# Eight-core attention and mixture-of-experts layer: preparation products moved to the head, centring from raw_o, keys ahead of two query tiles

## The chip, the cores and the metric

One Trainium2 chip, all 8 cores. Each core runs the same program on its own half of one of four sequences. The metric is the device time of the slowest core in microseconds (us): a program is as fast as its last core. The engines of a core are TensorE (PE, matmul), VectorE (DVE), ScalarE (ACT), GpSimd (POOL) and SyncE (SP, which here issues all transfers). Each runs its own program in order; semaphores tie them together.

## What is computed

A layer in two steps, each on a layer-normed input with a residual. The step that the change touches is the first:

```
x: (4, 1024, 256)
z = layernorm(x)
q = z @ Wq.T + bq ; k = z @ Wk.T + bk ; v = z @ Wv.T + bv     # 16 heads of 16 channels
q = softmax(q, over a head's channels) ; k = softmax(k, over the tokens)
state = k^T v per head ; out = q @ state
out = (out - mean(out)) * rsqrt(var(out) + eps) * ln_g + ln_b
x = x + out @ Wo.T + bo
x = x + routed_and_shared_experts(layernorm(x))               # 4 chosen of 16 experts, and a shared one
```

The mean of `out` is taken out ahead of time: with G = diag(ln_g) Wo.T, `(out - mean) G` is `out (G - column mean of G)`. So the weights G are *centred* (the mean of each column subtracted), and the constant row `ln_b @ Wo.T + bo` is added with the residual. The two sums over channels that this needs are the **preparation products**.

## The kernel before

Each core holds its own 512 tokens (tiles 0 to 3 of 128) and the other half of its sequence (tiles 4 to 7), as the softmax over keys runs over all 1024 tokens. Products are taken in fp32r with an operand split in a high and a low part (`_hi`, `_lo`), three products each: ACT makes a high part by a copy, POOL (weights) or DVE (activations) the low part by a subtraction.

The order on each engine is written out by hand, one list of calls per engine. What matters here, by engine:

- **SP** (lines 243 to 253) issues x of the own half, the identity, raw_k, the other half of x in two parts, raw_q, columns (biases and gains by channel, with the gate's weights), rows, masks, raw_o, raw_v, and then the weights of the experts.
- **PE** starts with warming products of ones (`warm`, line 298: 14, then 4 behind the wait for x, then 5 behind the wait for its variance), whose results nobody reads. Then come `x_turn_pair(0)` and `(1)` (transposes of own tiles, line 306), the six key products of own tiles (`key_pair`, line 326), `query(0)` (tiles 0 and 1, line 356), `x_turn(1)` (transposes of tiles 4 to 7, line 315), `query(1)` (tiles 2 and 3), `key()` (keys of half 1, line 338), `prepare_wo()` (lines 379 and 381), `e_turn` (transposes of the key exponentials, 391), `x_by_e` (x times exponentials, 399), `q_turn` (transposes of the softmaxed queries, 424), `state_sum` (412), and the rest.
- **ACT** makes the high parts: raw_k (790), own x (`x_high_pair`, 691), raw_q (794), then the logarithm and the exponential of the second layer-norm group (`ln_root("x2")`, 661 and 663), x of half 1 (`x_high`, 698), the two scalings of raw_o into `o_gain` (802), the key exponentials (704) and the query exponential (812).
- **DVE** makes statistics and normalisation, low parts (`x_low`, 927), the greatest key and query (`key_top`, `q_max`, 948), the query bias (`q_bias`, 942), `centre_wo` (962, 964), the low part of the gate (1153).
- **POOL** makes the low parts of the weights (1203 for raw_k and raw_q), `o_bias` (1227), the subtraction and the scaling of the query softmax (1236, 1241), and `x_const` (1243).

PE waits in `prepare_wo` for the scaled `o_gain` of ACT and `o_bias` of POOL; `q_turn` waits for the queries (`q_soft`) and also for the centring. The products write PSUM bank 2, which is also the first bank of `x_turn(1)` and, later, of `q_turn`.

Of the kernel before, what the change touches and what calls it, by code (L numbers as in the profile page):

```python
# [21 lines left out]
P = 128  # L22
# [26 lines left out]
def layer_kernel(nc, x, weights, rows, columns, identity, masks, out):  # L49
# [16 lines left out]
    with ExitStack() as ctx:  # L66
# [25 lines left out]
        o_bias = sb("o_bias", [P, KC, P])  # L92
# [57 lines left out]
        PREP_BANK = 2  # L150
        E_BANK = ((4, 6), (5, 7))
# [31 lines left out]
        gain_done, bias_done, prep_full = sem("gain_done"), sem("bias_done"), sem("prep_full")  # L183
        centred, row_done, const_done = sem("centred"), sem("row_done"), sem("const_done")
# [55 lines left out]
        def _(sp):  # L240
            own = x[0:TOK, :].rearrange("(p t) c -> p t c", t=OWN)
            other = x[TOK:SEQ, :].rearrange("(p t) c -> p t c", t=OWN)
            sp.dma_start(x_tok[:, 0:OWN, :], own).then_inc(x_in[0], 16)
            sp.dma_start(ident_c[:], identity).then_inc(ident_in, 16)
# [4 lines left out]
            sp.dma_start(col_c[:], columns).then_inc(columns_in, 16)  # L249
            sp.dma_start(row_c[:], rows.partition_broadcast(P)).then_inc(rows_in, 16)  # L250
            sp.dma_start(mask_c[:], masks).then_inc(mask_in, 16)
            sp.dma_start(raw_o[:].rearrange("p k c -> p (k c)"), weights[:, 3 * PIECE:4 * PIECE]).then_inc(o_in, 16)
# [41 lines left out]
        def _(pe):  # L294
# [15 lines left out]
            def x_turn(h):  # L310
                for c in range(KC):
                    for t in range(OWN):
                        if c == 0:
                            pe.wait_ge(*xn_ready(h * OWN + t))
                        mm = pe.transpose(bank[:, XT_BANK[h][c], t * P:(t + 1) * P],
                                          xn[:, h * OWN + t, c * P:(c + 1) * P], ident)
                    mm.then_inc(xT_full, 1)
# [43 lines left out]
            def query(j):  # L361
                if j == 0:

                    pe.wait_ge(xT_lo_done, KC)
                    pe.wait_ge(q_w_hi, 1)
                    pe.wait_ge(q_w_lo, 1)
                for t in (2 * j, 2 * j + 1):
                    mm = tokens_by_weights(bank[:, Q_BANK[j], (t % 2) * C:(t % 2 + 1) * C], xT_hi, xT_lo, t, Q_W,
                                           t % 2 == 0)
                mm.then_inc(q_full, 1)  # L370

            def prepare_wo():

                pe.wait_ge(ones_set, 1)
                pe.wait_ge(gain_done, KC)
                pe.wait_ge(bias_done, KC)
                pe.wait_ge(xT_lo_done, 2 * KC)
                for k in range(KC):
                    pe.matmul(bank[:, PREP_BANK, 0:C], ones_c[:], o_gain[:, k, :], start=k == 0, stop=k == KC - 1)
                for k in range(KC):  # L380
                    mm = pe.matmul(bank[:, PREP_BANK, C:2 * C], o_bias[:, k, :], raw_o[:, k, :],
                                   start=k == 0, stop=k == KC - 1)
                mm.then_inc(prep_full, 1)
# [32 lines left out]
            def q_turn():  # L416
# [3 lines left out]
                pe.wait_ge(centred, KC)  # L420
                pe.wait_ge(row_done, 1)
# [157 lines left out]
            warm(4, 7)  # L579
            pe.wait_ge(var_ready, LN_ORDER["x0"] + 1)  # L580
            warm(5, 7)
# [11 lines left out]
            query(0)  # L593
            x_turn(1)
            query(1)
            key()
            prepare_wo()
# [4 lines left out]
            x_by_e(1, 0)  # L602
            q_turn()
            state_sum(0)
# [49 lines left out]
        def _(act):  # L654
# [136 lines left out]
            for j in range(2):  # L791
                x_high_pair(j)
            act.wait_ge(q_in, 16)
            a.activation(w_hi[:, Q_W:Q_W + PIECE], raw_q[:], ACT.Copy).then_inc(q_w_hi, 1)
            ln_root("x2")
# [3 lines left out]
            act.wait_ge(o_in, 16)  # L799
            act.wait_ge(columns_in, 16)  # L800
            for k in range(KC):
                a.activation(o_gain[:, k, :], raw_o[:, k, :], ACT.Identity, scale=ln_g[:, k:k + 1]).then_inc(
                    gain_done, 1)
# [50 lines left out]
        def _(dve):  # L854
# [103 lines left out]
            def centre_wo():  # L958

                dve.wait_ge(prep_full, 1)  # L960
                for k in range(KC):
                    v.tensor_tensor(o_gain[:, k, :], o_gain[:, k, :], bank[:, PREP_BANK, 0:C],
                                    ALU.subtract).then_inc(centred, 1)
                v.tensor_tensor(o_row[:], bank[:, PREP_BANK, C:2 * C], b_o, ALU.add).then_inc(row_done, 1)

# [167 lines left out]
            for c in range(KC):  # L1133
                key_top(0, c)
            x_low(1)
            dve.wait_ge(columns_in, 16)
            dve.wait_ge(rows_in, 16)
            q_bias(0)
            q_max(0)
            for c in range(KC):  # L1140
                then(key_top(1, c))
                key_shift(c)
# [3 lines left out]
            centre_wo()  # L1146
            q_total()
            for c in range(KC):
                key_sum(c)
            e_out(1)  # L1150

            dve.wait_ge(gate_hi, 1)
            v.tensor_tensor(gate_parts[:, :, 1, :], gate_w, gate_parts[:, :, 0, :].bitcast(F32),
                            ALU.subtract).then_inc(gate_lo, 1)
# [43 lines left out]
        def _(pool):  # L1198
# [22 lines left out]
            pool.wait_ge(columns_in, 16)  # L1221
            pool.wait_ge(rows_in, 16)
            pool.wait_ge(ones_set, 1)
            pool.wait_ge(xn_dve, 6)
            for k in range(KC):

                g.tensor_scalar(o_bias[:, k, :], ones_c[:], ln_b[:, k:k + 1], float(C), ALU.mult,
                                ALU.mult).then_inc(bias_done, 1)
# [11 lines left out]
            for j in range(2):  # L1240
                g.tensor_tensor(heads(j), heads(j), of_heads(q_sum[:, 1, :], j), ALU.mult).then_inc(q_soft, 1)
            pool.wait_ge(row_done, 1)
# [63 lines left out]
```

## Time and profile before

| | us |
|---|---|
| median of 3 runs | 107.55 (107.42 to 107.97) |
| the profiled execution: time | 107.43 |
| the profiled execution: span of its slowest core (core 1) | 105.6 |
| spans of the eight cores | 104.6 to 105.6 |
| PE busy | 101.1 |
| DVE busy | 76.3 |
| ACT busy | 51.6 |
| POOL busy | 36.5 |

Times in rows are microseconds from the start of the span of the core that is named; without a name it is core 1. Busy time of PE counts from a matmul's start to a modelled end, and matmuls overlap, so PE's busy time alone doesn't show how tightly its program is packed; the chain of work and the starts in the timeline do. A matmul of fp32 operands is executed as two instructions, so the counts of rows for ones, identity and the preparation products differ from the calls.

### The profile page before, as it was taken

Reading aid. Unit: us, or ns where it says so; the run is one execution under the profiler, and the core shown is the slowest. Engines: PE = TensorE matmul, PEld = TensorE weight load, DVE = VectorE, ACT = ScalarE, POOL = GpSimd, SP = SyncE. Lnnn points to the kernel's source line nnn. Section 1 sums busy time; section 2 is a strip of 40 time slices with the busy share of each in tenths; the row PEclk is TensorE's granted clock in tenths of the full one; section 3 lists DMA queues with packets and bytes.
Section 4 is the critical chain, followed back from the end, with each engine's and each line's share of the span. In section 5 each row is a group of like instructions: output and inputs, shape, how many; then the busy total and the mean of one; then the engine's idle time right before and its main releaser. Section 6 shows DMA issues by size and latency. Waiting matters only on the chain.

```text
span 105.6 us, 1753 instructions; the slowest of 8 cores (104.6 to 105.6 us)
## 1 busy us (share of the span) xinstructions
PE 101.1 (96%) x606; PEld 89.9 (85%) x606; DVE 76.3 (72%) x198; ACT 51.6 (49%) x113; POOL 36.5 (35%) x35
## 2 busy tenths in 40 slices
PE   6998999999999999999999999999999999999990
PEld 6997999879999899899988888888888888888880
DVE  0079988897936788942786279959999777777481
ACT  4017439669563557646982948445646411111100
POOL 0003542379794400029100185763667500000000
PEclk9999999999999999999999999999999999999999
DMA  1999999101501400003620095999438000000005
GB/s 51 230 278 241 245 350 340 74 0 16 183 6 26 175 0 0 0 0 76 212 115 0 12 230 149 316 295 313 195 50 341 6 0 0 0 6 0 0 0 199
DMA packets 4216, 12.50 MB, mean 118 GB/s; under 512 B 608, under 2 KB 1120, under 8 KB 3824
## 3 DMA queue, kind: packets, MB, share of 16 engines
q1 hardware_dynamic: 4208, 12.39, 38.9%
q8 instruction: 5, 0.08, 0.3%
q14 instruction: 3, 0.02, 0.1%
HBM read 11.83 MB, written 0.56 MB: 117 GB/s over the span
## 4 chain that ended last, share of the span: by engine, by line
PE 90%; DVE 4%; ACT 3%; issue 1%; DVEq 0%
PE bank L524 26%; PE bank L560 23%; PE bank L298 8%; PE bank L399 7%; PE bank L326 3%; PE bank L356 3%; PE bank L571 3%; PE bank L338 3%; PE bank L446 2%; PE bank L458 2%; PE bank L484 2%; PE bank L391 1%; PE bank L412 1%; PE bank L438 1%; ACT xe L674 1%; PE bank L511 1%
## 5 line engine op out<-in xcount | busy, mean ns | idle before, releaser
L1208 POOL TENSOR_TENSOR w_lo<-raw_f,w_hi 128x512 fp32r<-128x512 f32 x20 | 25.7, 1291 | 32.5 <-ACT w_hi L720 19.9
L756 ACT ACTIVATE xT_hi<-bank 128x512 fp32r<-128x512 f32 x20 | 12.0, 600 | 21.6 <-DVE bank L1107 21.5
L1114 DVE TENSOR_TENSOR xT_lo<-bank,xT_hi 128x512 fp32r<-128x512 f32 x20 | 13.6, 682 | 3.4 <-ACT xT_hi L756 3.3
L524 PE MATMUL bank<-f_hi,w_hi 128*128 128x512 f32 (+1 forms) x48 | 13.7, 366 | 0.0
L524 PE MATMUL bank<-f_lo,w_hi 128*128 128x512 f32 (+1 forms) x48 | 13.2, 357 | 0.2 <-DVE f_lo L1029 0.2
L524 PE MATMUL bank<-f_hi,w_lo 128*128 128x512 f32 (+1 forms) x48 | 13.1, 354 | 0.0
L720 ACT ACTIVATE w_hi<-raw_f 128x512 fp32r<-128x512 f32 x20 | 12.2, 626 | 0.0
L298 PE MATMUL bank<-ones_c 128*128 128x128 f32 x66 | 11.0, 338 | 1.1 <-DVE eps_c L1118 1.1
L1107 DVE SCALAR_TENSOR_TENSOR bank<-bank,e_chan 128x512 f32<-128x512 f32 x16 | 11.2, 699 | 0.5
L298 PEld LDWEIGHTS bank<-ones_c 128*128 128x128 f32 x66 | 10.6, 252 | 1.1 <-DVE eps_c L1118 1.1
L560 PE MATMUL bank<-xT_hi,w_hi 128*128 128x512 f32 x36 | 11.1, 389 | 0.0
L560 PE MATMUL bank<-xT_hi,w_lo 128*128 128x512 f32 x36 | 11.1, 389 | 0.0
L560 PE MATMUL bank<-xT_lo,w_hi 128*128 128x512 f32 x36 | 11.1, 389 | 0.0
L524 PEld LDWEIGHTS bank<-f_lo,w_hi 128*128 128x128 f32 x48 | 8.5, 188 | 1.6 <-DVE f_lo L1029 0.4
L524 PEld LDWEIGHTS bank<-f_hi,w_lo 128*128 128x128 f32 x48 | 8.5, 188 | 1.3
L524 PEld LDWEIGHTS bank<-f_hi,w_hi 128*128 128x128 f32 x48 | 8.4, 189 | 1.2
L1103 DVE SCALAR_TENSOR_TENSOR e_chan<-bank,e_tok 128x512 f32<-128x512 f32 x8 | 5.5, 688 | 4.0 <-PE bank L524 2.8
L399 PE MATMUL bank<-e_tok,xn 128*128 128x128 f32 x64 | 7.7, 277 | 0.2 <-ACT e_tok L709 0.2
L560 PEld LDWEIGHTS bank<-xT_hi,w_lo 128*128 128x128 f32 x36 | 6.8, 188 | 1.4
L560 PEld LDWEIGHTS bank<-xT_hi,w_hi 128*128 128x128 f32 x36 | 6.8, 188 | 1.4
L560 PEld LDWEIGHTS bank<-xT_lo,w_hi 128*128 128x128 f32 x36 | 6.8, 188 | 1.4
L399 PEld LDWEIGHTS bank<-e_tok,xn 128*128 128x128 f32 x64 | 7.4, 192 | 0.5 <-ACT e_tok L709 0.5
(170 smaller groups left out, 172.3 us busy)
## 6 DMA issues: line engine op xcount, KB each, us to landing
raw_f<-weights SPq DMA_DIRECT2D x10, 512.0 KB, 7.6
e_tok<-g_dram SPq DMA_DIRECT2D x2, 1024.0 KB, 6.6
xn<-g_dram SPq DMA_DIRECT2D x1, 1024.0 KB, 9.1
x_tok<-x SPq DMA_DIRECT2D x1, 512.0 KB, 4.3
x_tok<-x SPq DMA_DIRECT2D x2, 256.0 KB, 6.0
xn<-g_dram SPq DMA_DIRECT2D x1, 512.0 KB, 5.2
row_c<-rows SPq DMA_DIRECT2D x1, 392.0 KB, 8.0
raw_k<-weights SPq DMA_DIRECT2D x1, 256.0 KB, 5.6
```

The source lines that it names most:

```text
L298: pe.matmul(bank[:, at, 0:P], ones_c[:], ones_c[:], start=True, stop=True)
L326: mm = pe.matmul(bank[:, K_BANK[0][c], tokens], w[:, at:at + P], a[:, k, tokens], start=j == 0 and w is w_hi and a is xT_hi and k == 0, st ...
L338: mm = pe.matmul(bank[:, K_BANK[1][c], :], w[:, at:at + P], a[:, k, TOK:2 * TOK], start=first, stop=last)
L399: mm = pe.matmul(bank[:, XE_BANK[c][k], c * P:(c + 1) * P], xn[:, t, k * P:(k + 1) * P], e_tok[:, t, c * P:(c + 1) * P], start=t == 0, sto ...
L524: mm = pe.matmul(bank[:, HID_BANKS[j % len(HID_BANKS)], tokens], w[:, at:at + P], a[:, k, tokens], start=n == 0, stop=n == 3 * KC - 1)
L560: mm = pe.matmul(bank[:, DOWN_BANKS[c], :], w[:, col:col + P], part[:, j % HB, :], start=j == 0 and n == 0, stop=j == CH - LATE - 1 and n ...
L720: a.activation(w_hi[:, f_columns(j)], f_raw(j), ACT.Copy).then_inc(f_w_hi, 1)
L756: a.activation(y_hi[:, j % HB, :], y, ACT.Copy).then_inc(y_hi_done, 1)
L1103: v.scalar_tensor_tensor(out=u[:, j % HB, :], in0=hid, scalar=0.0, in1=g_of(e), op0=ALU.max, op1=ALU.mult).then_inc(weighed, 1)
L1107: v.scalar_tensor_tensor(out=bank[:, Y_BANKS[j % YR], :], in0=hid, scalar=0.0, in1=u[:, j % HB, :], op0=ALU.max, op1=ALU.mult).then_inc(ro ...
L1114: v.tensor_tensor(y_lo[:, j % HB, :], bank[:, Y_BANKS[j % YR], :], y_hi[:, j % HB, :].bitcast(F32), ALU.subtract).then_inc(y_lo_done, 1)
L1208: g.tensor_tensor(w_lo[:, f_columns(j)], f_raw(j), w_hi[:, f_columns(j)].bitcast(F32), ALU.subtract).then_inc(f_w_lo, 1)
```

## The change

- `prepare_wo` now takes its operands straight: the columns `ln_g` and `ln_b`, broadcast to 128 columns, against raw_o. It needs no scaled copy, so ACT's two scalings and POOL's two `o_bias` products go. It stands on PE behind 14 + 2 warming products and ahead of the last one (before: 14 + 4 + 5), and waits for columns and raw_o, which SP now issues second and third.
- ACT copies both results out of PSUM (`prep`, in the buffer `xe`) behind `x_high_pair`, and ahead of `ln_root("x2")` and raw_q's high part, which change places. `x_turn(1)` waits for these copies.
- DVE centres in one pass per half, from raw_o, ln_g and prep, behind `key_top(0)`; the row with the bias is a step of its own (`bias_row`) between the two key maxima, and `q_max(0)` comes after them; `e_out(1)` moves ahead of `key_sum`; the low part of the gate goes to POOL, behind the scaling of the queries.
- PE's order: keys of half 1 ahead of query tiles 2 and 3; `state_sum(0)` ahead of `q_turn`.

```diff
@@ SP
             sp.dma_start(x_tok[:, 0:OWN, :], own).then_inc(x_in[0], 16)
+            sp.dma_start(col_c[:], columns).then_inc(columns_in, 16)
+            sp.dma_start(raw_o[:].rearrange("p k c -> p (k c)"), weights[:, 3 * PIECE:4 * PIECE]).then_inc(o_in, 16)
             sp.dma_start(ident_c[:], identity).then_inc(ident_in, 16)
...
-            sp.dma_start(col_c[:], columns).then_inc(columns_in, 16)
...
-            sp.dma_start(raw_o[:].rearrange("p k c -> p (k c)"), weights[:, 3 * PIECE:4 * PIECE]).then_inc(o_in, 16)
@@ PE
             def x_turn(h):
+                pe.wait_ge(prep_out, 2)
...
             def prepare_wo():
-                pe.wait_ge(ones_set, 1)
-                pe.wait_ge(gain_done, KC)
-                pe.wait_ge(bias_done, KC)
-                pe.wait_ge(xT_lo_done, 2 * KC)
-                for k in range(KC):
-                    pe.matmul(bank[:, PREP_BANK, 0:C], ones_c[:], o_gain[:, k, :], start=k == 0, stop=k == KC - 1)
-                for k in range(KC):
-                    mm = pe.matmul(bank[:, PREP_BANK, C:2 * C], o_bias[:, k, :], raw_o[:, k, :],
-                                   start=k == 0, stop=k == KC - 1)
+                pe.wait_ge(columns_in, 16)
+                pe.wait_ge(o_in, 16)
+                for part, column in enumerate((ln_g, ln_b)):
+                    for k in range(KC):
+                        mm = pe.matmul(bank[:, PREP_BANK, part * C:(part + 1) * C],
+                                       column[:, k:k + 1].broadcast_to([P, P]), raw_o[:, k, :],
+                                       start=k == 0, stop=k == KC - 1)
                 mm.then_inc(prep_full, 1)
...
             def q_turn():
-                pe.wait_ge(centred, KC)
-                pe.wait_ge(row_done, 1)
...
             pe.wait_ge(x_in[0], 16)
-            warm(4, 7)
+            warm(2, 7)
+            prepare_wo()
             pe.wait_ge(var_ready, LN_ORDER["x0"] + 1)
-            warm(5, 7)
+            warm(1, 7)
...
-            query(0)
+            query((0, 1))
             x_turn(1)
-            query(1)
             key()
-            prepare_wo()
+            query((2, 3))
...
             x_by_e(1, 0)
+            state_sum(0)
             q_turn()
-            state_sum(0)
             x_by_e(1, 1)
@@ ACT
             for j in range(2):
                 x_high_pair(j)
+            act.wait_ge(prep_full, 1)
+            a.activation(prep[:, 0:C], bank[:, PREP_BANK, 0:C], ACT.Copy, scale=1.0 / C).then_inc(prep_out, 1)
+            a.activation(prep[:, C:2 * C], bank[:, PREP_BANK, C:2 * C], ACT.Copy).then_inc(prep_out, 1)
+            ln_root("x2")
             act.wait_ge(q_in, 16)
             a.activation(w_hi[:, Q_W:Q_W + PIECE], raw_q[:], ACT.Copy).then_inc(q_w_hi, 1)
-            ln_root("x2")
...
-            act.wait_ge(o_in, 16)
-            for k in range(KC):
-                a.activation(o_gain[:, k, :], raw_o[:, k, :], ACT.Identity, scale=ln_g[:, k:k + 1]).then_inc(
-                    gain_done, 1)
@@ DVE
             def centre_wo():
-                dve.wait_ge(prep_full, 1)
+                dve.wait_ge(prep_out, 2)
+                dve.wait_ge(o_in, 16)
                 for k in range(KC):
-                    v.tensor_tensor(o_gain[:, k, :], o_gain[:, k, :], bank[:, PREP_BANK, 0:C],
-                                    ALU.subtract).then_inc(centred, 1)
-                v.tensor_tensor(o_row[:], bank[:, PREP_BANK, C:2 * C], b_o, ALU.add).then_inc(row_done, 1)
+                    v.scalar_tensor_tensor(out=o_gain[:, k, :], in0=raw_o[:, k, :], scalar=ln_g[:, k:k + 1],
+                                           in1=prep[:, 0:C], op0=ALU.mult, op1=ALU.subtract)
+            def bias_row():
+                v.tensor_tensor(o_row[:], prep[:, C:2 * C], b_o, ALU.add).then_inc(row_done, 1)
...
             for c in range(KC):
                 key_top(0, c)
+            dve.wait_ge(columns_in, 16)
+            centre_wo()
             x_low(1)
-            dve.wait_ge(columns_in, 16)
             dve.wait_ge(rows_in, 16)
             q_bias(0)
+            then(key_top(1, 0))
+            key_shift(0)
+            bias_row()
+            then(key_top(1, 1))
+            key_shift(1)
             q_max(0)
-            for c in range(KC):
-                then(key_top(1, c))
-                key_shift(c)
             q_bias(1)
             q_max(1)
             e_out(0)
-            centre_wo()
             q_total()
+            e_out(1)
             for c in range(KC):
                 key_sum(c)
-            e_out(1)
-            dve.wait_ge(gate_hi, 1)
-            v.tensor_tensor(gate_parts[:, :, 1, :], gate_w, gate_parts[:, :, 0, :].bitcast(F32),
-                            ALU.subtract).then_inc(gate_lo, 1)
@@ POOL
-            for k in range(KC):
-                g.tensor_scalar(o_bias[:, k, :], ones_c[:], ln_b[:, k:k + 1], float(C), ALU.mult,
-                                ALU.mult).then_inc(bias_done, 1)
...
                 g.tensor_tensor(heads(j), heads(j), of_heads(q_sum[:, 1, :], j), ALU.mult).then_inc(q_soft, 1)
+            pool.wait_ge(gate_hi, 1)
+            g.tensor_tensor(gate_parts[:, :, 1, :], gate_w, gate_parts[:, :, 0, :].bitcast(F32),
+                            ALU.subtract).then_inc(gate_lo, 1)
```

## Rows read from the trace of the kernel before

**Rows 1.** The chain that ended last: start us, us, what (pieces of it)
```profile
1.05 8.29 PE bank L298 x46
...
13.67 1.44 PE bank L356 x12
15.11 0.87 PE bank L315 x8
...
17.41 2.75 PE bank L338 x12
20.16 0.86 PE bank L379 x4
...
30.39 0.45 PE bank L412 x4
```

**Rows 2.** Windows, line 298: window, PE busy (instructions touched), clock, DMA share, GB/s
```profile
3.00:5.00 2.00, 2.00 (x11) 1.00 1.05 242
...
7.50:9.00 1.50, 1.50 (x16) 1.00 0.97 266
```

**Rows 3.** Timeline of PE on core 0: start us, us, line, operation, out<-in
```profile
8.20 1.04 PE L306 MATMUL bank<-ident_c,xn 128*128 128x128 f32 x8
```

**Rows 4.** Timeline of PE on core 1: first transposes, first query product
```profile
9.18 1.04 PE L306 MATMUL bank<-ident_c,xn 128*128 128x128 f32 x8
...
13.51 0.40 PE L356 MATMUL bank<-w_hi,xT_hi 128*128 128x256 f32 x2
```

**Rows 5.** The cores: span, mean granted clock
```profile
core 0: 104.8 us, clock 0.996
core 1: 105.6 us, clock 1.000
```

**Rows 6.** Timeline of SP on core 1: two issues of transfers
```profile
1.64 0.42 SPq L245 DMA_DIRECT2D raw_k<-weights  x1
...
3.05 0.43 SPq L248 DMA_DIRECT2D raw_q<-weights  x1
```

**Rows 7.** DMA issues, core 1: count, size, us from issue to landing
```profile
raw_k<-weights SPq DMA_DIRECT2D x1, 256.0 KB, 5.6
raw_q<-weights SPq DMA_DIRECT2D x1, 256.0 KB, 6.4
```

**Rows 8.** DMA issues, core 0
```profile
raw_k<-weights SPq DMA_DIRECT2D x1, 256.0 KB, 6.2
```

**Rows 9.** Timeline of ACT, core 1 (in brackets the idle time before)
```profile
9.82 1.09 ACT L691 ACTIVATE xT_hi<-bank 128x512 fp32r<-128x512 f32 x2 [0.40 <-PE bank L306]
10.79 0.63 ACT L794 ACTIVATE w_hi<-raw_q 128x512 fp32r<-128x512 f32 x1
11.31 0.29 ACT L661 ACTIVATE root<-mv,eps_c 128x4 f32<-128x4 f32 x1
...
15.58 1.09 ACT L698 ACTIVATE xT_hi<-bank 128x512 fp32r<-128x512 f32 x2 [1.54 <-PE bank L315]
...
24.19 1.06 ACT L812 ACTIVATE q_tok<-q_tok 128x1024 f32<-128x1024 f32 x1
...
34.34 0.38 ACT L764 ACTIVATE w_hi<-bank 128x256 fp32r<-128x256 f32 x1 [1.24 <-PE bank L438]
```

**Rows 10.** Timeline of POOL, core 1
```profile
11.50 1.30 POOL L1203 TENSOR_TENSOR w_lo<-raw_q,w_hi 128x512 fp32r<-128x512 f32 x1 [0.66 <-ACT w_hi L794]
...
22.80 1.06 POOL L1236 TENSOR_TENSOR q_tok<-q_tok,q_top 128x512 f32<-128x512 f32 x1 [0.26 <-DVE q_top L948]
...
27.17 2.07 POOL L1241 TENSOR_TENSOR q_tok<-q_tok,q_sum 128x512 f32<-128x512 f32 x2 [0.84 <-DVE q_sum L956]
```

**Rows 11.** Timeline of DVE, core 1
```profile
16.21 1.29 DVE L927 TENSOR_TENSOR xT_lo<-bank,xT_hi 128x512 fp32r<-128x512 f32 x2 [0.64 <-ACT xT_hi L698]
17.42 0.68 DVE L942 TENSOR_TENSOR q_tok<-bank,row_c 128x512 f32<-128x512 f32 x1
...
22.03 0.69 DVE L948 TENSOR_REDUCE q_top<-q_tok 128x32 f32<-128x512 f32 x1
```

More of the change, by code:

```diff
@@ L91, in layer_kernel @@
         o_gain = sb("o_gain", [P, KC, C])
-        o_bias = sb("o_bias", [P, KC, P])
         q_hi = sb("q_hi", [P, KC, TOK], F32R)
@@ L150, in layer_kernel @@
         PREP_BANK = 2
+        prep = xe[:].rearrange("p k c -> p (k c)")
         E_BANK = ((4, 6), (5, 7))
@@ L182, in layer_kernel @@
         qT_full, qT_out = sem("qT_full"), sem("qT_out")
-        gain_done, bias_done, prep_full = sem("gain_done"), sem("bias_done"), sem("prep_full")
-        centred, row_done, const_done = sem("centred"), sem("row_done"), sem("const_done")
+        prep_full, prep_out = sem("prep_full"), sem("prep_out")
+        row_done, const_done = sem("row_done"), sem("const_done")
         bv_done = sem("bv_done")
@@ L359, in tokens_by_weights, with query @@
                 return mm
-            def query(j):
-                if j == 0:
+            def query(tiles):
+                if tiles[0] == 0:
                     pe.wait_ge(xT_lo_done, KC)
@@ L366, in query @@
                     pe.wait_ge(q_w_lo, 1)
-                for t in (2 * j, 2 * j + 1):
-                    mm = tokens_by_weights(bank[:, Q_BANK[j], (t % 2) * C:(t % 2 + 1) * C], xT_hi, xT_lo, t, Q_W,
+                for t in tiles:
+                    mm = tokens_by_weights(bank[:, Q_BANK[t // 2], (t % 2) * C:(t % 2 + 1) * C], xT_hi, xT_lo, t, Q_W,
                                            t % 2 == 0)
-                mm.then_inc(q_full, 1)
+                    if t % 2:
+                        mm.then_inc(q_full, 1)
             def prepare_wo():
-                pe.wait_ge(ones_set, 1)
-                pe.wait_ge(gain_done, KC)
-                pe.wait_ge(bias_done, KC)
-                pe.wait_ge(xT_lo_done, 2 * KC)
-                for k in range(KC):
-                    pe.matmul(bank[:, PREP_BANK, 0:C], ones_c[:], o_gain[:, k, :], start=k == 0, stop=k == KC - 1)
-                for k in range(KC):
-                    mm = pe.matmul(bank[:, PREP_BANK, C:2 * C], o_bias[:, k, :], raw_o[:, k, :],
-                                   start=k == 0, stop=k == KC - 1)
+                pe.wait_ge(columns_in, 16)
[5 more added lines that the diff above has]
+                                       start=k == 0, stop=k == KC - 1)
                 mm.then_inc(prep_full, 1)
@@ L1220, in _ @@
             split_lo(q_w_hi, Q_W, raw_q[:], q_w_lo)
-            pool.wait_ge(columns_in, 16)
             pool.wait_ge(rows_in, 16)
-            pool.wait_ge(ones_set, 1)
             pool.wait_ge(xn_dve, 6)
-            for k in range(KC):
-                g.tensor_scalar(o_bias[:, k, :], ones_c[:], ln_b[:, k:k + 1], float(C), ALU.mult,
-                                ALU.mult).then_inc(bias_done, 1)
             pool.wait_ge(mask_in, 16)
```

## Prediction

> **What bounds the kernel now.** I read the chain of work that ended last first. It is TensorE (PE) nearly throughout: from 1.05 us on it runs along PE's program almost without a break [rows 1]. So the first reading is that a microsecond taken out of PE's program is a microsecond of the time, as long as no wait fills the hole. In the chain the two preparation products (four matmuls, eight instructions; the first product's four have a row, 0.86 us, and the second's take as long) lie at 20.16 to 21.89 us, between the last key product and the transposes of the exponentials [rows 1].
>
> The second reading is the head of PE's program, where nothing is computed: 46 instructions (23 warming matmuls) for 8.29 us [rows 1]. The windows of that line show two paces: 11 matmuls touch 2.0 us early, 16 touch 1.5 us later [rows 2], about 0.2 and 0.1 us each, which is PE's lower and higher clock level (1.2 and 2.4 GHz), although the granted clock is printed as 1.00 in both windows. The third reading is what that does to the cores: core 0 reaches its first transposes at 8.20 us and core 1 at 9.18 us [rows 3, 4], and their spans are 104.8 and 105.6 us [rows 5]. The order is the same and the gap nearly (0.98 against 0.8 us): the start of the first transposes, S, sets the end of a core, and the last core sets the time. On core 1 S is set by the warming products themselves, which run up to it.
>
> **The change part by part.** I follow core 1, where the time is 107.43 us for the profiled execution (105.6 us of span and 1.83 around it), against the median of 107.55.
>
> *Products out of the middle.* Two times 0.86 us leave PE's program between key and e_turn [rows 1]: -1.72 us.
>
> *Products into the head.* Six of the 23 warming matmuls go (4+5 become 2+1), twelve instructions. At the higher level an instruction of 128 columns takes 0.87/8 = 0.109 us (the eight transposes of x_turn) [rows 1], so 1.31 us go and 1.72 come: S is later by 0.41 us if only PE counts. But the products also wait for raw_o, and PE's program stands behind that wait, x_turn_pair included. raw_o takes the place in SP's queue that raw_k has now: third, after x and one small transfer, same 256 KB. raw_k is issued at 1.64 us and lands 5.6 us later, at 7.24, on core 1, and 6.2 us after issue on core 0, near 7.85 [rows 6 to 8]. From the landing to S lie a start of about 0.1, the products' 1.72 and one warming matmul, 0.22: S = 9.3 to 9.9 us, where PE alone gives 9.18 + 0.41 = 9.59. In the version before an early core such as core 0 could be quick; now each core waits for its raw_o, and the last counts. Ends: +0.41 and +0.75; I take +0.6, as one of eight cores will lie near the upper one.
>
> The transfers that are pushed back (identity, raw_k, both halves of the other x, raw_q) each move back by about one place. The last part of x then lands where raw_q does now, 3.05 + 6.4 = 9.45 us [rows 6, 7], about when VectorE (DVE) comes to it; I cost this at nothing on such a core. If it is late, its statistics hold back ACT's logarithm, and what stands behind it (next step).
>
> *ACT's order in front of the query weights.* Now ACT takes the high part of the first two token tiles at 9.82, the next two behind it, and raw_q's high part at 10.79, 0.97 us after the start; GpSimd's (POOL) low part of it is done at 12.80, before query needs it [rows 9, 10]. In the changed kernel two copies of 128x256 from PSUM come first (0.38 us for one, about 0.28 each in sequence; these two have no other cover), then the logarithm and exponential of the second layer-norm group (0.29 and its like, about 0.4 in sequence), and only then raw_q (0.63) and POOL (1.30 plus 0.08). Counted from the first high copy: 0.97 + 0.56 + 0.44 + 0.63 + 0.08 + 1.30 = 3.98, and 0.07 to PE. PE's six key pairs are done 13.67 - 9.82 = 3.85 after that copy in the chain, which counts ends, and the first query matmul begins at 13.51 - 9.82 = 3.69 [rows 1, 4]. Start against start, 4.05 - 3.69, query waits about 0.36 us, whatever S is. Behind this wait on PE stand x_turn, key and all the rest. Ends 0 and 0.7 (the logarithm waiting for late x); I take 0.36.
>
> *Keys ahead of query tiles 2 and 3.* Now query(1), 1.43 us, lies between x_turn(1) and key (the same twelve matmuls as query(0), which has the row) [rows 1] and hides the copies of the transposes. Let X be the start of x_turn(1) in the chain, 15.11. ACT's two copies run from 15.58 to 16.67 [rows 9], DVE's low parts from 16.21 to 17.50 [rows 11]. Without the cover the first key matmul starts at about X+1.2, the second waits for the second copy, X+1.7, and after that nothing is late: the first key half is done at X+3.0 and the second at X+4.37, against 0.87+2.75 = X+3.62 without a wait [rows 1]. The stall is +0.75 us. So at e_turn PE has -1.72+0.75 = -0.97, plus what S and the query wait have cost.
>
> *The query chain.* q_bias(1) and q_max(1) need query tiles 2 and 3, which now come last. On DVE the work from q_bias(0) (17.42) to the end of q_max(1) (22.72) takes 5.30 us [rows 11] and holds one wait for key, about 0.2, that goes; the new bias_row, half the width of a 0.68 us addition, comes in with about 0.35. q_max(1) thus ends some 0.1 us later against X than now (ends 0 and 0.4). POOL's subtraction follows (1.06), and ACT's exponential, which is now held until 24.19 by key exponentials, although POOL is done at 23.86 [rows 9, 10]. In the changed kernel ACT is free by then, so the exponential begins about 0.2 us earlier against X. From it the chain is as now, to POOL's last multiplication, which ends at 29.24 [rows 10]; q_turn starts right behind it at present, so it has no slack to give. So q_turn gains 0.2, and not 0.97, and PE waits for it: the new last wait. state_sum(0), 0.45 us [rows 1], moved ahead of q_turn, falls into this wait and brings its own 0.45. At x_by_e(1,1) the change stands at -0.65 plus S plus the query wait; everything after that goes on from PE as before.
>
> *The rest.* ACT's two scalings into o_gain, POOL's two o_bias products, DVE's read of PSUM in centre_wo go; centring in DVE (two 128x256 operations) fits between key_top(0) and x_low(1), where DVE idles for 0.64 us now [rows 11] and for 0.36 us more by the query wait; if that cover is gone it delays x_low by up to its own length, some 0.7 us. The low part of the gate moves from DVE to POOL, where it stands behind q_soft and ahead of x_const; the gate needs it more than 10 us later. All at nothing.
>
> Sum: -0.65 + 0.6 + 0.36 = +0.31 us; 107.43 + 0.31 = 107.74, say **107.8 us**.
>
> At the head PE now stands idle for raw_o on a core whose clock rose early, where it was kept busy by warming products; both paces are in one program here [rows 2]. The Trainium skill, "TensorE: Matmul & The Clock Gate", Part 1 (the HAM clock gate), says that the throttled clock is the default state and that activity releases it; the two windows agree with that. By the rows alone the products cost 1.72 us and the sum stays 107.7; by the rule, where the idle time counts, the third rival below is the result.
>
> **The rivals.**
> *Faster.* The raw_q split is in time and the query chain is not the last wait (DVE's part shorter than I reckon): then only -1.72 + 0.41 + 0.75 = -0.56 is left, 106.9 us. For it: PE's slack against the query chain is only some 0.3 us. Against: the sequence on ACT adds 1.0 us in front of raw_q, and now it has 0.7 to spare. Chance 0.12.
> *Slower.* raw_o is late on one core. The place is PE's wait ahead of x_turn_pair(0); the price is the landing itself: with a landing at L, S is L+2.06, and the time 107.43 - 0.65 + 0.36 + (L + 2.06 - 9.18). It is slower by over 0.5% (108.09) from L = 8.1 on, and at L = 8.6 gives 108.6. For it: core 0's 7.85 in this one execution, and any of eight cores decides. Against: 7.24 on core 1. Chance 0.27.
> *Not hidden.* PE stays at the lower level through the products, as activity is missing. Then they take 3.44 instead of 1.72 us at the head: +1.72 on the sum, 109.5 us. Against: on core 1 the warming alone brings the clock up before they start. Chance 0.04.
>
> **How the numbers follow.** My forecast, 107.8, has 0.57; it spans 107.1 (S +0.41, no query wait) to 108.2 (S +0.75, query wait 0.6). A difference within 0.5% of 107.55, that is 0.54 us, is about what a measurement of this kernel can't tell from no change. The range for 8 in 10 takes the faster rival's edge and the slower one's middle: 107.0 to 108.6. Faster than 107.01: 0.12, the first rival; slower than 108.09: 0.29, the second and third with a little of the forecast's upper edge and less what of them falls short; between: 0.59.
>
> **What would show it.** Right: the products at about 7.5 us with PE idle ahead of them on early cores; first transposes at 9.6 to 9.9 us on all cores, closer together than now; idle time on PE ahead of L356's first query matmul that ends with POOL's low part of raw_q, ahead of the second key pass that ends with ACT's copy, and ahead of q_turn that ends with POOL's q_tok. Wrong: q_turn without a wait, or first transposes still between 8.0 and 9.2 us, would make the kernel faster than I say; products at the 0.42 us pace, or a landing of raw_o after 8.1 us, slower.

## The result, and the profile of the changed kernel

The changed kernel takes 108.33 us (median; 108.05 to 108.79), the kernel before 107.55 (107.42 to 107.97): a ratio of 1.0073, with a 95% interval of 1.0048 to 1.0098. So it is slower, by 0.78 us, where I had said 107.8 and "within 0.5%". The profiled execution took 108.33, against 107.43 before, and the last core is another one than in [rows 5]. In some executions of some kernels a die runs at a lower granted clock and takes longer: medians here are over all executions, ratios leave those out, and rows are from cores at a mean clock of 0.995 or more. The cores of the changed kernel (span, mean granted clock):

```profile
core 0: 106.0 us, clock 1.000
...
core 6: 106.6 us, clock 0.997
core 7: 106.4 us, clock 0.996
```

The chain that ended last, on core 6 of the changed kernel (start us, us, what):

```profile
3.06 7.11 DMA x_tok<-x
10.19 1.42 DVE stats L912 x4
...
13.40 1.08 DVE root L888
14.98 1.05 DVE xn L905 x3
...
17.94 1.29 DVE xT_lo L925 x2
19.28 1.88 PE bank L340 x7
```

In [rows 1] this stretch was PE's own program from 1.05 us on. Now this part of the chain begins with a transfer, the first of the two parts of the other half of x, issued at 3.06 and landed 7.1 us later, and runs along DVE until 19.28. What it did to PE can be read from PE's timeline on core 6 (in brackets the idle time before and what ended it):

```profile
7.54 1.89 PE L381 MATMUL bank<-raw_o,col_c 128*128 128x256 f32 x8
...
9.49 1.04 PE L306 MATMUL bank<-ident_c,xn 128*128 128x128 f32 x8
...
14.60 0.47 PE L358 MATMUL bank<-w_hi,xT_hi 128*128 128x256 f32 x2 [0.40 <-POOL w_lo L1203]
...
16.11 1.04 PE L317 MATMUL bank<-ident_c,xn 128*128 128x128 f32 x8
17.39 0.99 PE L340 MATMUL bank<-xT_hi,w_hi 128*128 128x512 f32 x2 [0.25 <-ACT xT_hi L697]
...
18.69 1.09 PE L340 MATMUL bank<-xT_lo,w_hi 128*128 128x512 f32 x2
...
22.43 1.03 PE L392 MATMUL bank<-ident_c,e_chan 128*128 128x128 f32 x8
...
30.05 0.61 PE L413 MATMUL bank<-raw_v,xe 128*128 128x128 f32 x4
30.65 1.09 PE L423 MATMUL bank<-ident_c,q_tok 128*128 128x128 f32 x8
```

The same timeline on core 0, where x came in time:

```profile
9.61 1.04 PE L306 MATMUL bank<-ident_c,xn 128*128 128x128 f32 x8
...
14.34 0.47 PE L358 MATMUL bank<-w_hi,xT_hi 128*128 128x256 f32 x2 [0.25 <-POOL w_lo L1203]
...
15.85 1.04 PE L317 MATMUL bank<-ident_c,xn 128*128 128x128 f32 x8
...
21.69 1.04 PE L392 MATMUL bank<-ident_c,e_chan 128*128 128x128 f32 x8
```

And in the kernel before, on core 1, the core I followed (rows beyond [rows 4]):

```profile
14.95 1.04 PE L315 MATMUL bank<-ident_c,xn 128*128 128x128 f32 x8
...
21.73 1.04 PE L391 MATMUL bank<-ident_c,e_chan 128*128 128x128 f32 x8
...
30.67 1.50 PE L399 MATMUL bank<-e_tok,xn 128*128 128x128 f32 x12
```

x_by_e(1,1), which is that last row before, begins at 30.84 on core 0 and 31.57 on core 6 of the changed kernel. So the stretches, as changes against core 1 of before, in us:

| stretch on PE | before | forecast | core 0 | core 6 |
|---|---|---|---|---|
| S, the first transposes | 9.18 | +0.60 | +0.43 | +0.31 |
| S to the first query product | 4.33 | +0.36 | +0.40 | +0.78 |
| query to x_turn(1) | 1.44 | 0 | +0.07 | +0.07 |
| x_turn(1) to e_turn | 6.78 | -0.97 | -0.94 | -0.46 |
| e_turn to x_by_e(1,1) | 8.94 | +0.32 | +0.21 | +0.20 |
| sum: start of x_by_e(1,1) | 30.67 | +0.31 | +0.17 | +0.90 |

Core 0 is near the forecast on every line, and cores 4 and 5 (ends at 105.6 and 105.8 us) look like it. Core 6 loses on two lines, S to query and x_turn(1) to e_turn, and the last core is the time. Cores 1 to 3 lose on the same two lines, but their first transposes began earlier (8.89 to 9.36 us), and so they end earlier. DVE's timeline on core 6 has the loss:

```profile
10.19 1.41 DVE L912 BATCH_NORM_STATS2 stats<-x_tok 128x6 f32<-128x256 f32 x4 [1.05 <-DMA x_tok<-x]
...
13.32 1.16 DVE L888 TENSOR_TENSOR root<-root 128x4 f32<-128x4 f32 x1
14.51 0.16 DVE L889 TENSOR_TENSOR root<-root 128x4 f32<-128x4 f32 x1
...
17.15 0.87 DVE L961 SCALAR_TENSOR_TENSOR o_gain<-raw_o,col_c,xe 128x256 f32<-128x256 f32 x2
17.94 1.28 DVE L925 TENSOR_TENSOR xT_lo<-bank,xT_hi 128x512 fp32r<-128x512 f32 x2
...
20.93 0.42 DVE L965 TENSOR_TENSOR o_row<-xe,row_c 128x256 f32<-128x256 f32 x1
```

with ACT and then POOL on the same core:

```profile
12.04 0.30 ACT L660 ACTIVATE root<-mv,eps_c 128x4 f32<-128x4 f32 x1 [0.28 <-DVE mv L869]
...
12.48 0.61 ACT L797 ACTIVATE w_hi<-raw_q 128x512 fp32r<-128x512 f32 x1
```

```profile
13.18 1.28 POOL L1203 TENSOR_TENSOR w_lo<-raw_q,w_hi 128x512 fp32r<-128x512 f32 x1 [1.64 <-ACT w_hi L797]
```

Two threads leave the late statistics. One goes by ACT's logarithm at 12.04 to raw_q's split, which stands behind it on ACT, to POOL, and ends as PE's wait at 14.60. The other stays on DVE: the variance's next step, L888, comes only after POOL has begun at 13.18, takes 1.16 us in place of 0.16, and ends when POOL ends; xn and so the centring move back, and the low part of the token transposes starts at 17.94 although ACT's first copy was there by 17.39. That is the wait within the third key pass on PE (18.69; 1.09 us long, on core 0 0.63).

The cores sort by these two threads. On cores 1, 3 and 6 the first query product starts 3.0 us after the statistics end (on core 2 3.3 us, as raw_q itself landed only at 12.0 there). From x_turn(1) to e_turn, cores 1, 3 and 6, where POOL held L888 up, take 6.31 to 6.33 us; core 2, where it was the next step, L889, takes 6.15; cores 4 and 5, where it was the third, 5.93; cores 0 and 7, where it was none, 5.84. So the second loss is this hold: without its 1.0 us DVE would have come to x_low(1) at 16.94 (an estimate, 17.94 - 1.00), ahead of ACT's first copy. Late x sets it up, as POOL's subtraction and L888 both follow the same statistics: on cores 1, 3 and 6 POOL begins 0.14 or 0.15 us ahead of L888.

The transfers, on core 6 (count, size, us from issue to landing):

```profile
x_tok<-x SPq DMA_DIRECT2D x2, 256.0 KB, 7.2
...
raw_o<-weights SPq DMA_DIRECT2D x1, 256.0 KB, 4.3
```

The last part of x was issued 0.95 us later than before, since two issues were put ahead of it. SP in the kernel before, core 1, and then in the changed kernel, core 6:

```profile
2.58 0.43 SPq L247 DMA_DIRECT2D x_tok<-x  x1
```

```profile
3.53 0.43 SPq L249 DMA_DIRECT2D x_tok<-x  x1
```

From issue to landing the two parts took 4.9 to 7.5 us over the cores before and 5.8 to 7.2 us now, so most of the delay is the later issue. raw_k was pushed back too, but on core 6 the first two key passes start 1.38 and 2.40 us after S, where before they started at 1.38 and 2.41.

raw_o itself was there at 1.64 + 4.3 = 5.9 us, long before its products at 7.54. It was late on one core, core 7 (1.64 + 6.3), whose PE waited for it:

```profile
8.04 1.96 PE L381 MATMUL bank<-raw_o,col_c 128*128 128x256 f32 x8 [0.52 <-DMA raw_o<-weights]
...
10.06 1.04 PE L306 MATMUL bank<-ident_c,xn 128*128 128x128 f32 x8
```

### The profile page after: what moved, and what is told of

It reads as the page before. It is cut to its first block, busy times and chain, and to the rows that moved or that the text cites. A ratio compares the mean times of both kernels' runs of the same rounds, so it can differ in the third digit from the quotient of the medians.

```text
span 106.6 us, 1725 instructions; the slowest of 8 cores (105.6 to 106.6 us)
## 1 busy us (share of the span) xinstructions
PE 101.3 (95%) x594; PEld 88.7 (83%) x594; DVE 78.8 (74%) x197; ACT 51.6 (48%) x113; POOL 36.0 (34%) x34
## 4 chain that ended last, share of the span: by engine, by line
PE 74%; DVE 11%; DMA 7%; ACT 3%; SPq 2%; issue 1%; DVEq 0%
PE bank L523 26%; PE bank L559 23%; PE bank L400 7%; DMA x_tok<-x 7%; PE bank L570 3%; PE bank L445 2%; PE bank L340 2%; PE bank L457 2%; PE bank L483 1%; PE bank L358 1%; DVE stats L912 1%; PE bank L392 1%; DVE xT_lo L925 1%; DVE k_top L930 1%; DVE root L888 1%
## 5 line engine op out<-in xcount | busy, mean ns | idle before, releaser
L298 PE MATMUL bank<-ones_c 128*128 128x128 f32 x54 | 9.7, 350 | 1.1 <-DVE eps_c L1119 1.1
L298 PEld LDWEIGHTS bank<-ones_c 128*128 128x128 f32 x54 | 9.3, 263 | 1.1 <-DVE eps_c L1119 1.1
```

Of the source, the lines that this page charges most:

```text
L298: pe.matmul(bank[:, at, 0:P], ones_c[:], ones_c[:], start=True, stop=True)
```

## The experiments

My theory after the result: the transfers issued early push the other half of x (and raw_q) back, and a core on which they land late sets the time; the order of the work by itself is worth nothing. The rivals: PE's wait for raw_o; the reordering itself (the query wait, or centring on DVE).

**1. Only the early transfers** (early_loads, from the kernel before).

```
+ sp.dma_start(col_c[:], columns)          # second in SP's queue
+ sp.dma_start(raw_o[:]..., weights[...])  # third; both gone from their old places
```

> The kernel before with only the two transfers moved: columns and raw_o issued second and third. Theory of late x: the other half of x lands near 9.7 to 10.7 us, about 1 us later than before, VectorE waits for it, and x_turn(1) and the low parts behind it come later: 0.3 to 0.6 us slower, 107.9 to 108.2 us. Rival (the place of the transfers is hidden, the loss lies in TensorE's and ScalarE's order): within 0.15 us of before, 107.5 to 107.7 us.

108.24 us, ratio 1.0051 (1.002 to 1.0082). The move of two issues alone makes the kernel slower, with no operation added and nobody waiting for raw_o any earlier than before. But the path is not the one that I expected: on core 1 (106.8 us, clock 0.998) DVE waits for x (1.12 and 0.44 us), and yet the landing that holds up the query product is that of raw_q, on ACT:

```profile
12.43 0.63 ACT L794 ACTIVATE w_hi<-raw_q 128x512 fp32r<-128x512 f32 x1 [2.14 <-DMA raw_q<-weights]
```

There the first query product starts at 14.55 us, where it was 13.51, and x_turn(1) to e_turn stays at 6.78. In the old order raw_q's split stands ahead of the logarithm that waits for x, in the new order behind it.

**2. All but the early transfers** (late_loads, from the changed kernel).

```
- sp.dma_start(col_c[:], ...), sp.dma_start(raw_o[:]..., ...)  # back to the old places
- pe.wait_ge(columns_in, 16); pe.wait_ge(o_in, 16)
- column[:, k:k+1].broadcast_to([P, P]), raw_o[:, k, :]
+ x_tok column,                          x_tok[:, 2 + k, :]
```

> The changed kernel with columns and raw_o back at their places in the queue; so that TensorE needn't wait for them, the preparation products take x_tok for both operands (their sums are then not those of the output weights). All other work and order are those of the changed kernel. Theory of late x: VectorE no longer waits, every core looks like the four cores whose x came in time (first query product 4.73 us after the first transposes, x_by_e(1,1) 21.2 us after them, where before has 21.5), and only the later first transposes are left, at most near 9.6 us: about 107.7 us, 0.6 less than the changed kernel. Rival (the loss lies in ScalarE's order ahead of raw_q and in the lost cover of the key products): 108.2 to 108.4 us, as the changed kernel.

107.58, ratio 0.9993 (0.9972 to 1.0015). So the moved products, the query wait, the key stall and centring on DVE come to nothing together, and what makes the changed kernel slower comes with the early transfers: their place in the queue, or PE's wait for raw_o, which this kernel doesn't have either. On the last core (core 2) the other half of x is in time, as the statistics row has no wait:

```profile
8.86 1.40 DVE L910 BATCH_NORM_STATS2 stats<-x_tok 128x6 f32<-128x256 f32 x4
```

**3. Early transfers kept, nobody waiting for raw_o on PE** (no_o_wait, from the changed kernel). The first two experiments can't tell late x from PE's wait for raw_o in the changed order; this one can.

```
- pe.wait_ge(columns_in, 16); pe.wait_ge(o_in, 16)
- column[:, k:k+1].broadcast_to([P, P]), raw_o[:, k, :]
+ x_tok column,                          x_tok[:, 2 + k, :]
```

> The changed kernel with its early transfers kept, but the eight matmuls of the products take pieces of the first half of x as operands, so that PE doesn't wait for raw_o or the columns (their sums are then not those of the output weights). Late x (my theory): the other half of x, raw_k and raw_q are as late as in the changed kernel, since the same bytes stand ahead of them, and only a core like core 7 there, which waited 0.52 us for raw_o, gains that: 108.1 to 108.3 us, ratio 1.005 to 1.007, with DVE's statistics of the other half still waiting about 0.5 to 1.0 us for x_tok on the last core. The rival, PE's wait for raw_o on one late core: with that wait gone the time falls to that of the kernel with both transfers at their old place, 107.5 to 107.7, ratio 1.000.

108.35, ratio 1.0059 (1.0039 to 1.0078): no gain that can be told from the changed kernel, and clear of experiment 2 (0.9972 to 1.0015), whose first transposes lie in the same place (8.42 to 9.53 us over the cores, here 8.42 to 9.62). So PE's wait for raw_o is not the cause, and the place of the transfers is. The profiled execution is the slowest of twelve (109.12 us), and its last core (core 4, 107.3 us) shows late x in its plainest form. DVE, then PE:

```profile
10.52 0.75 DVE L910 BATCH_NORM_STATS2 stats<-x_tok 128x6 f32<-128x256 f32 x2 [2.35 <-DMA x_tok<-x]
11.58 0.75 DVE L910 BATCH_NORM_STATS2 stats<-x_tok 128x6 f32<-128x256 f32 x2 [0.31 <-DMA x_tok<-x]
```

```profile
9.62 1.04 PE L306 MATMUL bank<-ident_c,xn 128*128 128x128 f32 x8
...
15.34 0.47 PE L358 MATMUL bank<-w_hi,xT_hi 128*128 128x256 f32 x2 [0.41 <-POOL w_lo L1201]
```

From S to the query product it takes 5.72 us, where core 0 of the changed kernel takes 4.73, with the same S (9.62 and 9.61). The next core, core 3 (106.6 us), takes 5.73 with a wait for x of 0.85 us. On the six cores on which the first root step (L888 in the changed kernel) was held by POOL, the query product starts 3.0 us after the statistics end.

**4. raw_q split ahead of the copies and the logarithm on ACT** (q_first, from the changed kernel): it takes the query wait out of the way of late x.

```
+ act.wait_ge(q_in, 16); a.activation(w_hi[raw_q part], raw_q, Copy)   # moved up
  act.wait_ge(prep_full, 1)   # the two copies, then logarithm and exponential
```

> The changed kernel with one thing undone on ScalarE: raw_q's high part is made ahead of the two copies of the preparation products and of the logarithm. The wait of TensorE ahead of the first query product should end on every core (4.33 us after the first transposes instead of 4.7 to 5.3). Theory of late x: on the slowest cores VectorE has normalised the other half of x only at 16.0 us, just ahead of the transposes at 16.1, so little is gained there, 0 to 0.25 us: 108.1 to 108.3 us. Rival (this wait is what the changed kernel loses): 0.4 to 0.7 us gained, 107.6 to 107.9 us.

108.34, ratio 1.0065 (1.0036 to 1.0095). On cores 3, 5 and 6 the stretch from S to query was 4.32 or 4.33 us again, so the query wait was rightly placed. But the time stayed, and the profile shows a wait that I had not named; ACT on core 2:

```profile
12.75 0.63 ACT L793 ACTIVATE w_hi<-raw_q 128x512 fp32r<-128x512 f32 x1 [2.20 <-DMA raw_q<-weights]
```

raw_q is pushed back by the same transfers. Reordering ACT only changes which late landing is waited for.

**5. The products left out** (no_prep, from the kernel before): what 1.72 us of PE's program are worth.

```
- for k in range(KC): pe.matmul(... ones_c[:], o_gain[:, k, :] ...)
- for k in range(KC): mm = pe.matmul(... o_bias[:, k, :], raw_o[:, k, :] ...)
```

> The kernel before, without its four preparation products on TensorE (the centring on VectorE then subtracts what lies in that bank, so the weights are not centred and the constant row is wrong). It measures what 1.72 us in that place are worth by themselves. Theory of the query chain: the exponential of the queries (24.19 us before) can start only when GpSimd's subtraction is done (23.86 us), so q_turn comes some 0.3 us earlier and no more: about 107.25 us. Rival, the chain of work read as it stands: TensorE's program is the bound and the whole 1.72 us are gained, about 105.8 us.

107.27, ratio 0.9968 (0.9944 to 0.9992): 0.0032 x 107.56 = 0.34 us came back of 1.72. PE on core 1 of this kernel waits twice where it waited for nothing before:

```profile
20.25 1.24 PE L385 MATMUL bank<-ident_c,e_chan 128*128 128x128 f32 x8 [0.83 <-ACT e_chan L698]
...
28.26 1.09 PE L418 MATMUL bank<-ident_c,q_tok 128*128 128x128 f32 x8 [0.20 <-POOL q_tok L1235]
```

The products were filling a hole that the exponentials leave, and behind it stands the query chain on POOL. The second of these waits is the reading behind my -0.65; the first I had not named.

**6. Only the keys ahead of query(1)** (key_order, from the kernel before; q_max(0) behind the key maxima).

```
+ key()
  query(1)
- key()
```

> The kernel before with one part of the change: on TensorE the keys of half 1 ahead of query tiles 2 and 3 (on VectorE q_max(0) behind the key maxima, as in the changed kernel). Preparation products, transfers and ScalarE as before. Theory (query(1) was the cover of the copies of the transposes): the key products stall 0.75 us, the exponential transposes and q_turn come 0.75 us later, about 108.3 us. Rival (the keys' exponentials start earlier and give back what the stall costs): within 0.2 us of before, about 107.6 us.

108.35, ratio 1.0065 (1.0049 to 1.0082). On core 2 x_turn(1) to e_turn is 22.50 - 14.95 = 7.55 us (7.55 to 7.58 over the cores), where it was 6.78: the key stall is 0.77 us, and I had 0.75.

```profile
14.95 1.04 PE L315 MATMUL bank<-ident_c,xn 128*128 128x128 f32 x8
16.23 0.99 PE L338 MATMUL bank<-xT_hi,w_hi 128*128 128x512 f32 x2 [0.25 <-ACT xT_hi L698]
...
22.50 1.04 PE L391 MATMUL bank<-ident_c,e_chan 128*128 128x128 f32 x8
```

**7. The last warming products out** (after_short, from the changed kernel).

```
- warm(2, 7)
- warm(1, 7)
```

> The changed kernel without the three warming matmuls that stand ahead of and behind the preparation products. First transposes come up to 0.65 us earlier, as far as raw_o's landing (5.8 to 7.9 us in the changed kernel) allows it. Theory of late x: the last cores are set by the landing of x and raw_q, so nothing or little is gained, 108.1 to 108.4 us. Rival (the later first transposes are the loss): 0.4 to 0.6 us gained, 107.7 to 107.9 us.

108.31, ratio 1.0066 (1.0043 to 1.009). S came to 8.5 to 9.2 us on the cores (8.9 to 10.1 in the changed kernel), and the time did not move: in the changed kernel S is no longer what the last core waits for. The last core here, core 5, has DVE waiting 0.50 us for x and takes 5.42 us from S to query.

**8. Centring behind q_max(1)** (centre_later, from the changed kernel).

```
- centre_wo()      # ahead of x_low(1)
- bias_row()       # ahead of key_top(1, 1)
  q_max(1)
+ centre_wo()
+ bias_row()
```

> The changed kernel with centre_wo and bias_row on VectorE behind q_max(1) instead of ahead of x_low(1) and between the key maxima. Where x is late, x_low(1) stood behind the centring (17.94 us on core 6, with its input there at 17.35). Theory of late x: the slowest cores gain 0.3 to 0.6 us, the others 0.1: about 107.9 us. Rival (the centring lies in idle time of VectorE on every core, as the prediction had it): within 0.15 us of the changed kernel, about 108.3 us.

109.41, ratio 1.0152 (1.0128 to 1.0176): my number missed by 1.5 us. What the move was meant for happened, as x_turn(1) to e_turn is 5.80 to 5.86 us on every core, late x or not. But DVE then does the centring beside POOL (core 6; DVE, POOL, PE):

```profile
23.75 1.67 DVE L961 SCALAR_TENSOR_TENSOR o_gain<-raw_o,col_c,xe 128x256 f32<-128x256 f32 x2
25.34 1.49 DVE L965 TENSOR_TENSOR o_row<-xe,row_c 128x256 f32<-128x256 f32 x1
```

```profile
25.10 2.87 POOL L1208 TENSOR_TENSOR w_lo<-raw_f,w_hi 128x512 fp32r<-128x512 f32 x2
```

```profile
27.49 3.84 PE L400 MATMUL bank<-e_tok,xn 128*128 128x128 f32 x32 [1.33 <-DVE e_tok L981]
```

The bias row took 1.49 us instead of 0.42 and the centring 1.67 instead of 0.87; e_out(0) came behind them, and PE waited 1.33 us.

**9. The same with POOL kept off** (centre_pool_free: experiment 8, and on POOL one more move).

```
- for j in (1, 2): f_split_lo(j)   # POOL
  q_soft
+ for j in (1, 2): f_split_lo(j)
```

> centre_later again (centring and bias row on VectorE behind q_max(1)), with GpSimd's two low parts of expert weights moved behind the scaling of the queries, so that GpSimd is idle while VectorE makes the bias row. In centre_later the bias row took 1.49 us and the two centrings 1.67, where the changed kernel has 0.42 and 0.87, and e_out behind them came 2.5 us late. Theory (VectorE's operations with two operands in SBUF are held while GpSimd works): the bias row takes 0.42 us again, e_out(0) starts near 25.7 us instead of 26.8, TensorE's x_by_e(0,1) waits no longer, 1.0 us less than centre_later: 108.2 to 108.5 us. Rival (they are slow in this place for another reason): the bias row stays near 1.5 us and the time at 109.4 us.

108.56, ratio 1.0082 (1.0054 to 1.011), just above what I expected. The bias row is back at 0.41 us (core 0), so POOL was what had slowed it. The centring, still beside POOL's subtraction for the queries, stays at 1.67, and e_turn to x_by_e(1,1) takes 9.45 us on core 0, where core 0 of the changed kernel takes 9.15; that takes back part of what the late cores gain. The time can't be told from that of the changed kernel.

```profile
23.82 1.67 DVE L961 SCALAR_TENSOR_TENSOR o_gain<-raw_o,col_c,xe 128x256 f32<-128x256 f32 x2
25.42 0.41 DVE L965 TENSOR_TENSOR o_row<-xe,row_c 128x256 f32<-128x256 f32 x1
```

**10. Three tries at a better kernel, from the one before.** split_prep puts the second product behind e_turn(0), into the hole of experiment 5, and shortens the last five warming products to two; split_only does the first alone, before_short the second.

```
+ prepare_row()   # the second product, behind e_turn(0)   (split_prep, split_only)
- warm(5, 7)
+ warm(2, 7)      # (split_prep, before_short)
```

> An attempt at a better kernel, from the kernel before: the first preparation product stays where it was, the second one (the constant row) goes behind e_turn(0), where TensorE waits for ScalarE's copy, and the last five warming matmuls become two. Theory of the query chain: the exponentials are turned 0.3 us earlier, ScalarE's query exponential starts at once behind GpSimd, and the second product fills idle time: 0.15 to 0.35 us gained, with up to 0.2 us of the first transposes, about 107.2 us. Rival (TensorE's program is the bound, and order in it is of no matter): 107.5 us.

> As split_prep, with all five of the last warming matmuls kept: the kernel before with nothing changed but the second preparation product behind e_turn(0). In split_prep most cores ended 0.3 to 0.4 us sooner than before, but in most executions one core ended about 1 us later. Theory (that core's clock rose later, as fewer warming products kept TensorE active): with the five products no core is late, and 0.15 to 0.35 us of before are gained, 107.2 to 107.4 us, with the runs as close together as before's. Rival (the moved product makes a core late, by a wait that the profile of a good execution doesn't show): the spread stays, 107.0 to 108.5 us, median 107.7.

> The kernel before with nothing changed but the last five warming matmuls, which become two. Theory of the late clock: most cores gain up to 0.2 us by earlier first transposes, but in most executions a single core ends near 1 us later: spread 107.1 to 108.6 us, median near 107.8. Rival: a gain of 0.1 to 0.3 us in every execution, 107.3 us.

107.76, ratio 1.001 (0.9981 to 1.0039); 107.49, 1.0003 (0.998 to 1.0026); 107.33, 0.9994 (0.9974 to 1.0014). None can be told from the kernel before. My theory of a clock that rises late with fewer warming products missed both times: split_only keeps them all, and its times still spread (106.96 to 108.31), and before_short has a median of 107.33 where the theory said 107.8. The last core of split_only, core 1, waited for raw_q on ACT:

```profile
11.04 0.63 ACT L797 ACTIVATE w_hi<-raw_q 128x512 fp32r<-128x512 f32 x1 [1.06 <-DMA raw_q<-weights]
```

That one core with a late landing decides here too is suggested by this row; no run isolates it.

## Why the prediction was right or wrong

The number was 0.5 us too low (107.8 for 108.33, within the range), and the class that I held likeliest was missed. That the range holds it is in part luck: the upper end of the range came from a late raw_o, which did not decide, and on core 6 S and the query and key lines erred in opposite ways (-0.29 against +0.42 and +0.51 us). By its steps:

**The failed step: "I cost this at nothing on such a core".** I let the transfers behind move "by about one place" and the last part of x land at 9.45 us, "about when VectorE (DVE) comes to it". Two issues went ahead of them, so they moved two places: with the issue at 3.53 my own 6.4 us give 9.93 (an estimate). And I did not size the first of the two parts, the one that DVE waited for on core 6, where it landed at 10.17 (3.06 + 7.11). I had written where the loss would show if it were late (the statistics hold back ACT's logarithm, and query waits up to 0.7 us; it became 0.78), but kept that as an end of the range and not as the case on the last core, although I had argued that the last core counts when I sized raw_o. Taken alone the early transfers cost 0.51% in the old order (experiment 1); in the new order the difference between the changed kernel and experiment 2 is 1.0073 - 0.9993, 0.8%. The intervals don't tell these apart. On the cores read, raw_q was the landing waited for in the old order and x in the new one; no run moves one of them without the other, so how the loss divides between them is not shown.

**A part of it that I had not seen.** The statistics also stand ahead of centring in DVE's program. I gave centring the idle time ahead of x_low(1) as its cover and named 0.7 us as the price without it. On core 6 that idle time was used up, by L888's 1.16 us beside POOL: x_turn(1) to e_turn gained 0.46 us instead of 0.94. Late x brings this about, but it can come without: in experiment 2 core 1, with x in time and its first transposes early (8.59), has the same step at 1.23 us and takes 6.30 us.

**Mis-sized: S, +0.6.** On core 6 it was +0.31, on core 0 +0.43 (PE alone: +0.41). raw_o landed at 5.8 to 6.9 us on seven cores, earlier than the 7.24 to 7.85 that I took from raw_k in the same place. I had read raw_k on two cores; over all eight it landed at 6.2 to 7.9. The transfer just ahead is also smaller now (19 KB of columns, where raw_k had 64 KB of identity); which of these counts is untested. Over the cores S was 8.89 to 10.06, no closer together than before (8.02 to 9.18), where I had 9.6 to 9.9 on all. On core 7 raw_o landed at 7.9, and S was 10.06, above my end of 9.9. So the slower rival's mechanism is there on one core and ends at 106.4 us, second to late x; experiment 3 shows that it does not decide. Two slips in the sums change nothing: by its own terms the forecast spans 107.2 to 108.1, not 107.1 to 108.2, and 0.1 + 1.72 + 0.22 is 2.04, not 2.06.

**Right.** The 1.72 us of the products are not to be had (0.34 of them, experiment 5). The query wait: 0.36 forecast, 0.40 on core 0. The key stall: 0.75 forecast, 0.77 in experiment 6. At e_turn -0.97 forecast, -0.94 on core 0. The query chain, and state_sum ahead of q_turn: state_sum begins at 30.05 and q_turn at 30.65 on core 6, 0.15 us later than state_sum's 0.45 would need, so the wait is there and state_sum lies in it. At x_by_e(1,1), from x_turn(1) on, I had -0.65 and core 0 has -0.73. And the order alone at no gain: experiment 2.

**The other rivals.** Faster: fell, the query chain is the wait (experiment 5). Not hidden: fell, the products take eight instructions in 1.89 us on core 6, the higher pace.

## What to carry to other kernels

An early transfer was paid for here by those behind it in the queue, which were issued 0.95 us later for the two put ahead: list what each of those lands for and how much room its reader has, on the slowest core and not on one core that was read. Before work is taken off the busiest engine, leave it out altogether once; that shows what the next chain allows (here 0.34 of 1.72 us). Work that looks movable may be the cover for something, as query(1) was for the copies (0.77 us) and DVE's idle time was for centring.

## What was unexpected of the hardware

DVE operations with both inputs in SBUF took up to seven times their length beside POOL. The bias row (128x256) took 0.42 us, then 1.49 us beside POOL's subtractions (experiment 8), and 0.41 us with these moved away (experiment 9). A step of 128x4 took 0.16 us, and 1.16 us when it began 0.14 us after POOL's subtraction; the two ended within 0.02 us of each other (13.32 + 1.16 and 13.18 + 1.28). The Trainium skill, "SBUF — State Buffer", section "SBUF: two separate sides", says that DVE and GpSimd share a pair of ports as an exclusive lock, held for a whole instruction by whichever starts first, also between a DVE operation with two SBUF inputs and a GpSimd operation that reads SBUF. The numbers here agree with that.

Landings of one transfer differ from core to core by more than the change was worth: raw_o, third in the queue of each core, took from 5.8 to 7.9 us after the start to land in one execution, and the second 256 KB of x in experiment 3 was there at 11.6 us on core 4, 0.8 to 1.8 us after the other cores had it.
